# One softmax row sum for a unit's diagonal tiles and its last full pair, with seven probability buffers and six query blocks

## The edit

A unit's steps are divided into segments: pairs of full tiles, and as the last segment the last full pair with the four diagonal tiles (in the first unit of a group, the diagonal tiles alone). GpSimd adds each tile of a segment to the segment's first buffer, and TensorE sums a segment once, three steps after its last tile. A schedule made when the program is built gives each step one of seven probability buffers; ScalarE waits for the addition that read a buffer, or for the sum, before it writes there. The query blocks lie in six buffers of 512 queries, in place of two of 2048.

```diff
-    NPR = 5
+    NPR = 7
+    NQ = 6
...
+    def segments(j):
+        full, last = list(range(j * TT)), list(range(j * TT, (j + 1) * TT))
+        pairs = [full[k:k + 2] for k in range(0, len(full), 2)]
+        return pairs[:-1] + [pairs[-1] + last] if pairs else [last]
+
+    SEG = [[(g * NSTEP + S0[j] + kt) for kt in seg] for g in range(NG) for j in range(NB) for seg in segments(j)]
+    SEG_OF = {x: s for s, seg in enumerate(SEG) for x in seg}
+    ADD_OF = {}
+    for x in range(NX_STEP):
+        if x != SEG[SEG_OF[x]][0]:
+            ADD_OF[x] = len(ADD_OF)
+    SUM_AT = 3
+    BUF, HELD_BY, until = [], [], [(0, None)] * NPR
+    for x in range(NX_STEP):
+        slot = min(range(NPR), key=lambda s: until[s][0])
+        seg = SEG[SEG_OF[x]]
+        BUF.append(slot)
+        HELD_BY.append(until[slot][1])
+        until[slot] = (seg[-1] + SUM_AT + 1 if x == seg[0] else x + 3, x)
...
-        qs = [sb(f"q_stack{s}", [P, HG, T], F32R) for s in range(2)]
+        qs = [sb(f"q_stack{s}", [P, HG, BLK], F32R) for s in range(NQ)]
...
+            def load_q(sp, b):
+                g, j = divmod(b, NB)
                 src = [a[g * P:(g + 1) * P, j * BLK:(j + 1) * BLK].rearrange("(h d) t -> d h t", h=HG)
                        for a in (q_hi, q_hi, q_lo)]
                 for c in range(3):
-                    sp.dma_start(qs[par][c * HD:(c + 1) * HD, :, j * BLK:(j + 1) * BLK].bitcast(F32), src[c]
-                                 ).then_inc(q_ld[par][j], 16)
+                    sp.dma_start(qs[b % NQ][c * HD:(c + 1) * HD, :, :].bitcast(F32), src[c]
+                                 ).then_inc(q_ld[b % NQ], 16)
...
-                    if u is not None and u // NB + 2 < NG:
+                    if u is not None and u + NQ < NG * NB:
                         sp.wait_ge(qk_done, x * HG)
-                        load_q(sp, u // NB + 2, u % NB)
+                        load_q(sp, u + NQ)
...
-                def add_pair(x):
+                def add_tile(x):
                     g, j, kt, n = step(x)
                     col = max(kt - j * TT, 0) * P
+                    head = SEG[SEG_OF[x]][0]
                     pool.wait_ge(ex_done, (x + 1) * HG)
-                    pool.wait_ge(pv_done, x)
-                    even, odd = pr[(x - 1) % NPR], pr[x % NPR]
-                    nc.gpsimd.tensor_tensor(even[:, :, col:], even[:, :, col:], odd[:, :, col:], ALU.add)\
-                        .then_inc(pair_done, 1)
+                    if x == head + 1:
+                        pool.wait_ge(pv_done, head + 1)
+                    else:
+                        pool.wait_ge(tile_added, ADD_OF[x])
+                    acc, tile = pr[BUF[head]], pr[BUF[x]]
+                    nc.gpsimd.tensor_tensor(acc[:, :, col:], acc[:, :, col:], tile[:, :, col:], ALU.add)\
+                        .then_inc(tile_added, 1)
 
                 for x in range(END):
-                    if x % 2 == 1 and x < NX_STEP:
-                        add_pair(x)
+                    if x in ADD_OF:
+                        add_tile(x)
...
-                        if x >= NPR:
-
-                            act.wait_ge(sm_done, (x - NPR) // 2 + 1)
+                        before = HELD_BY[x]
+                        if before in ADD_OF:
+
+                            act.wait_ge(tile_added, ADD_OF[before] + 1)
+                            act.wait_ge(pv_done, before + 1)
+                        elif before is not None:
+
+                            act.wait_ge(sm_done, SEG_OF[before] + 1)
...
-                def total(x):
-                    g, j, kt, n = step(x)
-                    if kt == 0 and x > 0:
+                    side_by_side(o_ps, x, [vs[g % 2][:, kt, h * HD:(h + 1) * HD] for h in range(HG)],
+                                 kt == 0, kt == STEPS[j] - 1).then_inc(pv_done, 1)
+
+                def total(s):
+                    seg = SEG[s]
+                    g, j, kt, n = step(seg[0])
+                    if kt == 0 and s > 0:
                         pe.wait_ge(s_cp, g * NB + j)
 
-                    pe.wait_ge(pair_done, x // 2 + 1)
-                    side_by_side(s_ps, x, [ones[:]] * HG).then_inc(sm_done, 1)
+                    pe.wait_ge(tile_added, ADD_OF[seg[-1]] + 1)
+                    side_by_side(s_ps, seg[0], [ones[:]] * HG, kt == 0, unit_ended(seg[-1]) is not None)\
+                        .then_inc(sm_done, 1)
...
-                            if x % 2 == 0 and x >= 4:
-                                total(x - 4)
+                            s = SEG_OF.get(x - SUM_AT)
+                            if s is not None and SEG[s][-1] == x - SUM_AT:
+                                total(s)
```

More of the change, by code:

```diff
@@ L606, in attention @@
         s_ps = ctx.enter_context(nc.psum_tensor("s_ps", [P, BLK], F32))
-        q_ld = [[sem(f"q_loaded{s}{j}") for j in range(NB)] for s in range(2)]
+        q_ld = [sem(f"q_loaded{s}") for s in range(NQ)]
         kv_ld = [[sem(f"kv_loaded{s}{j}") for j in range(NB)] for s in range(2)]
@@ L621, in attention @@
         pv_done = sem("pv_done")
-        pair_done = sem("pair_added")
+        tile_added = sem("tile_added")
         sm_done = sem("sum_done")
@@ L629, in attention @@
         with nc.Block() as block:
-            def load_q(sp, g, j):
-                par = g % 2
+            def load_q(sp, b):
+                g, j = divmod(b, NB)
                 src = [a[g * P:(g + 1) * P, j * BLK:(j + 1) * BLK].rearrange("(h d) t -> d h t", h=HG)
@@ L651, in store_m @@
                 for h in range(HG):
-                    sp.dma_start(qs[g % 2][QK_ROWS:QK_ROWS + 1, h, j * BLK:(j + 1) * BLK].bitcast(F32),
+                    sp.dma_start(qs[(g * NB + j) % NQ][QK_ROWS:QK_ROWS + 1, h, :].bitcast(F32),
                                  m_row[j % 2][h * TT:(h + 1) * TT, :].bitcast(F32)).then_inc(m_ld[j], 16)
@@ L668, in _ @@
                 for j in range(NB):
-                    load_q(sp, 0, j)
+                    load_q(sp, j)
                     load_kv(sp, 0, j)
@@ L677, in _ @@
                         for j in range(NB):
-                            load_q(sp, 1, j)
+                            if NB + j < NQ:
+                                load_q(sp, NB + j)
                             load_kv(sp, 1, j)
@@ L743, in exponentials @@
                         act.wait_ge(qk_done, x * HG + h + 1)
-                        nc.scalar.activation(pr[x % NPR][:, h, col:], sT[(x * HG + h) % NS][:, col:],
+                        nc.scalar.activation(pr[BUF[x]][:, h, col:], sT[(x * HG + h) % NS][:, col:],
                                              ACT.Exp, scale=SCALE).then_inc(ex_done, 1)
@@ L763, in _ @@
                     if u is not None:
-                        act.wait_ge(sm_done, (x - 2) // 2)
+                        act.wait_ge(sm_done, SEG_OF[x - 3] + 1)
                         nc.scalar.activation(s_sb[u % 2][:], s_ps[:], ACT.Copy).then_inc(s_cp, 1)
@@ L838, in entry @@
                         pe.wait_ge(kv_ld[g % 2][j], (g // 2 + 1) * 64)
-                        pe.wait_ge(q_ld[g % 2][j], (g // 2 + 1) * 48)
+                        b = g * NB + j
+                        pe.wait_ge(q_ld[b % NQ], (b // NQ + 1) * 48)
                     w = BLK if c < j else max((r + 1) * P, 2 * P)
-                    q0 = j * BLK + r * P
-                    nc.tensor.matmul(dst[:, 0:w], qs[g % 2][0:QK_ROWS, h, q0:q0 + P],
+                    nc.tensor.matmul(dst[:, 0:w], qs[(g * NB + j) % NQ][0:QK_ROWS, h, r * P:(r + 1) * P],
                                      ks[g % 2][0:QK_ROWS, h, c * BLK:c * BLK + w], start=True, stop=True)\
@@ L856, in scores @@
                     last = nc.tensor.matmul(dst[:, col:], ks[g % 2][0:QK_ROWS + 1, h, kt * P:(kt + 1) * P],
-                                            qs[g % 2][0:QK_ROWS + 1, h, j * BLK + col:(j + 1) * BLK],
+                                            qs[(g * NB + j) % NQ][0:QK_ROWS + 1, h, col:],
                                             start=True, stop=True)
@@ L864, in scores, with side_by_side @@
                     last.then_inc(qk_done, 1)
-                def side_by_side(dst, x, lhs):
+                def side_by_side(dst, x, lhs, first, last):
                     g, j, kt, n = step(x)
@@ L869, in side_by_side @@
                     for h in range(HG):
-                        last = nc.tensor.matmul(dst[h * HD:(h + 1) * HD, col:], lhs[h], pr[x % NPR][:, h, col:],
-                                                start=(kt == 0), stop=(kt >= STEPS[j] - (1 if dst is o_ps else 2)))
-                    return last
+                        done = nc.tensor.matmul(dst[h * HD:(h + 1) * HD, col:], lhs[h], pr[BUF[x]][:, h, col:],
+                                                start=first, stop=last)
+                    return done
                 def weigh(x):
@@ L879, in weigh @@
                         pe.wait_ge(o_cp, g * NB + j)
```

(12 more changed lines are left out.)

## What the kernel has to compute

```python
xn = _layernorm(x, axis=-1)
scores = jnp.einsum('bhqd,bhkd->bhqk', q, k)          # q, k, v: projections of xn, 16 heads x 32
scores = jnp.where(causal, scores, -jnp.inf)
attn = jax.nn.softmax(scores / np.sqrt(HEAD_DIM), axis=-1)
ctx = jnp.einsum('bhqk,bhkd->bhqd', attn, v)
x = x + jnp.einsum('bsa,oa->bso', ctx, W_o) + b_o + ffn(xn)
```

## Where the time went without the edit

| | |
|---|---|
| time, median of 3 runs | 3542.84 us (3540.8 to 3545.89) |
| profiled execution: time, span | 3540.08 us, 3538.4 us |
| granted TensorE clock, mean | 0.989 |
| PE busy | 3451.3 us (98%) |
| DVE busy | 2304.0 us (65%) |
| ACT busy | 1740.3 us (49%) |
| POOL busy | 1580.4 us (45%) |
| DMA | 314.60 MB, mean 89 GB/s |

### One profiled run, no edit

The page is one execution under the profiler, slowest core; times in us unless marked ns, Lnnn a source line. Parts: engine busy times, 40 slices in busy tenths (PEclk is TensorE's granted clock), DMA queues, the critical chain, the costliest instruction groups (busy, mean ns, idle before and its releaser), DMA issues. The chain is left out here.

```text
span 3538.4 us, 52610 instructions
## 1 busy us (share of the span) xinstructions
PE 3451.3 (98%) x19536; PEld 2122.0 (60%) x19536; DVE 2304.0 (65%) x4925; ACT 1740.3 (49%) x3363; POOL 1580.4 (45%) x597
## 2 busy tenths in 40 slices
PE   7999999999998899999999999999999999999799
PEld 5887887887886454554545554554545555554387
DVE  6554554555454777777777777777787787787122
ACT  4333333333332256666656665666566566566511
POOL 1212111221213255565565565565565565565644
PEclk9999999999999799999999999999999999999899
DMA  5343244234324813313313313313313313300277
GB/s 158 111 134 90 90 126 119 84 101 128 105 84 114 153 40 73 82 40 72 82 40 72 82 40 73 81 40 72 82 40 72 82 40 72 73 10 10 75 249 267
DMA packets 219744, 314.60 MB, mean 89 GB/s; under 512 B 17632, under 2 KB 84192, under 8 KB 219488
## 3 DMA queue, kind: packets, MB, share of 16 engines
q1 hardware_dynamic: 211040, 294.46, 32.2%
q10 hardware_dynamic: 8448, 16.78, 1.3%
HBM read 176.43 MB, written 134.22 MB: 88 GB/s over the span
## 5 line engine op out<-in xcount | busy, mean ns | idle before, releaser
L744 ACT ACTIVATE probs<-scores_t 128x512 f32<-128x512 f32 (+3 forms) x2560 | 1228.7, 534 | 903.5 <-PE scores_t L856 451.1
L723 POOL TENSOR_TENSOR probs<-probs 128x2048 f32<-128x2048 f32 (+1 forms) x320 | 1184.2, 3701 | 916.2 <-ACT probs L744 916.2
L789 DVE TENSOR_REDUCE m_part<-scores 128x1 f32<-128x512 f32 x1536 | 954.6, 681 | 199.5 <-PE scores L842 194.8
L842 PE MATMUL scores<-k_stack,q_stack 96*128 96x512 f32 (+2 forms) x2560 | 1031.0, 407 | 27.9 <-DMA v_group<-v_all 18.5
L856 PE MATMUL scores_t<-q_stack,k_stack 97*128 97x512 f32 (+2 forms) x2560 | 1003.0, 397 | 7.8 <-DMA q_stack<-m_row 4.6
L856 PEld LDWEIGHTS scores_t<-q_stack,k_stack 97*128 97x128 f32 x2560 | 484.8, 190 | 552.0 <-ACT probs L744 279.9
L794 DVE CUSTOM_DVE_ANT_0 junk<-scores,tri 128x128 f32<-128x128 f32 (+3 forms) x1024 | 466.2, 489 | 275.7 <-PE scores L842 261.6
L870 PE MATMUL o_ps<-probs,v_group 128*32 128x512 f32 (+3 forms) x5120 | 601.4, 542 | 0.4 <-ACT probs L744 0.4
L842 PEld LDWEIGHTS scores<-k_stack,q_stack 96*128 96x128 f32 x2560 | 502.1, 197 | 101.2 <-DVE m_part L789 25.1
L210 POOL TENSOR_TENSOR x_block<-x_block,bias 128x512 f32<-128x512 f32 x68 | 137.5, 2050 | 626.9 <-DVE xn L328 626.9
L464 PE MATMUL ring<-a_hi,w_hi 128*128 128x512 f32 x768 | 304.7, 397 | 8.1 <-DVE f_out L438 3.0
(11 more groups left out here) (86 smaller groups left out, 3319.7 us busy)
## 6 DMA issues: line engine op xcount, KB each, us to landing
q_stack<-q_hi SPq DMA_DIRECT2D x128, 256.0 KB, 4.6
k_stack<-k_hi SPq DMA_DIRECT2D x128, 256.0 KB, 6.4
x_block<-in_x SPq DMA_DIRECT2D x17, 1024.0 KB, 6.5
q_hi<-st_hi SPq DMA_DIRECT2D x64, 256.0 KB, 2.6
q_lo<-st_lo SPq DMA_DIRECT2D x64, 256.0 KB, 3.3
k_hi<-st_hi SPq DMA_DIRECT2D x64, 256.0 KB, 3.4
k_lo<-st_lo SPq DMA_DIRECT2D x64, 256.0 KB, 4.3
v_all<-v_st SPq DMA_DIRECT2D x64, 256.0 KB, 2.3
```

Of the source, the lines that this page charges most:

```text
L723: nc.gpsimd.tensor_tensor(even[:, :, col:], even[:, :, col:], odd[:, :, col:], ALU.add)\
L744: nc.scalar.activation(pr[x % NPR][:, h, col:], sT[(x * HG + h) % NS][:, col:], ACT.Exp, scale=SCALE).then_inc(ex_done, 1)
L789: nc.vector.tensor_reduce(dst, mx[s][:], AX_X, ALU.max).then_inc(mx_freed, 1)
L842: nc.tensor.matmul(dst[:, 0:w], qs[g % 2][0:QK_ROWS, h, q0:q0 + P], ks[g % 2][0:QK_ROWS, h, c * BLK:c * BLK + w], start=True, stop=True)\
```

## Timing with the edit

Change in run time: -1.1%.

| | before | after |
|---|---|---|
| time, median (4 runs each) | 3544.36 us | 3504.59 us (3502.68 to 3514.44) |
| ratio | | 0.9894, 95% interval 0.9874 to 0.9915 |
| profiled execution: time, span | 3540.08, 3538.4 us | 3502.68, 3501.0 us |
| first to last score step of attention | 2150.8 us | 2107.4 us |
| one group of heads, groups 2 to 15, mean | 133.26 us | 130.46 us |

A forecast was written before the change was run, and what follows sets the result against it. TensorE was taken to bound the attention stage: from 3544 us before, 78 us of removed row sums come off and 10 us are given back for VectorE's waits, predicting 3475 us, range 3460 to 3502.

The forecast's parts named there:

- TensorE bounds the stage, and the sums that go are all on its path: Attention stage: row sums hold TensorE with nothing overlapping; 20 per group become 13, removing 48 full-width and 64 of 256 columns.
- A sum holds TensorE for 0.97 us, half that if narrow, 78 us in all: Attention's row sums on TensorE: 48 full ones at 0.97 us plus 64 narrow at an estimated 0.49 us, 78 us saved.
- VectorE will catch TensorE more often, 10 us given back: Attention's shorter steps: VectorE's reciprocals and maxima hold TensorE more often and three score buffers have less slack, costing 10 us.
- GpSimd has room, and seven buffers leave some steps of delay: Attention's additions: 27 per group for 20, about 31% more elements, fit GpSimd's 761 us of waiting; seven buffers absorb delay.
- The way to the other side, 2 us lost at each of 64 diagonals: Attention's diagonals: GpSimd falls behind, ScalarE or TensorE waits, 128 us lost, about 3593 us; slower by over 0.2%: chance 0.05.

## Review

### Why the forecast had the way right and the size wrong

Attention works on 16 groups of four heads; a group has four units (blocks of 512 queries) of 4, 8, 12 and 16 steps, one for each tile of 128 keys. The main cause of the outcome: TensorE was the engine that attention waited for, and the change took 7 of 20 row sums per group off it, which is worth 69 us; with the sums put back in pairs and the new buffers kept, the kernel took 3543.6 us, as before. Of the 69 us the kernel keeps 40 (3544.4 to 3504.6 us). About 22 us go back in two steps per group in which VectorE, and no longer TensorE, sets the pace, 2 us in one step of the last group, and 6 us at the end. The forecast was 3475 us, in a range of 3460 to 3502.

- *TensorE bounds the stage, and the sums that go are all on its path:* right for the sums. Wherever a wide sum went, its step got 0.85 to 0.87 us shorter, in each of the 14 inner groups.
- *A sum holds TensorE for 0.97 us, half that if narrow, 78 us in all:* too much by 9 us. It was read from the start of the sum to the start of what follows, but a step without a sum has such a stretch too: 0.99 us from the weighing to the next scores without a sum, 1.85 us with one. The difference, 0.86 us, is the price; half of that, 0.43 us, is what a narrow sum cost. The forecast could have had this from a step without a sum in the trace before.
- *VectorE will catch TensorE more often, 10 us given back:* the right mechanism and the step that failed most, since it measured 22 us. VectorE has to take the row maxima of four score tiles and invert a piece of the denominators (a reciprocal), 3.3 us from start to start, in the first step of the second unit of a group, where TensorE's step went from 3.28 to 2.42 us. The step behind it got 0.65 us longer. In the third unit VectorE is through with the same work 3.90 us after its first step begins, that step went from 3.84 to 2.99 us, and the one behind it got 0.75 us longer. 16 x 1.40 = 22 us. Cutting just these two pieces of reciprocal from 128 to 8 columns gave 12 us of it back (3492.8 us; by the groups, 130.46 to 129.49 us, it is 15.5 us). The 10 us were a guess over the whole stage; what was needed was to lay VectorE's work beside each step that loses a sum. The trace before had a sign of it: the 10 us for which VectorE held TensorE there were one wait of 0.72 us in each group, in the first step of the third unit. The fourth unit's first step lost 0.85 us as well, and gave nothing back; VectorE has no reciprocal there, but that this is the reason was not tested.
- *GpSimd has room, and seven buffers leave some steps of delay:* right for the sums and buffers of the inner groups. GpSimd did fall behind, and one output copy per group waited 1.1 us for its normalization. But with the normalization moved ahead of an addition, that wait was gone and the same step still took 3.82 us, since VectorE held it as long. Only with the reciprocals cut does it show (3.50 us with it, 3.09 us with the diagonal additions cut as well). In the last group, where TensorE has less to do, a sum waited 2.65 us for GpSimd's additions, and its step lost some 2 us.
- *Nothing was said of the end of attention:* there GpSimd's delay is on the path. TensorE's last sum came 1.4 us behind the last weighing before and 7.0 us after, and the stretch from the last score weights to the end grew from 206.2 to 212.5 us. With the two reciprocals cut it was 212.3 us, and with the diagonal additions cut to 8 columns as well 204.8 us.
- *The way to the other side, 2 us lost at each of 64 diagonals:* did not happen. Waits of ScalarE for an addition were 0.2 us at most, and TensorE waited for a sum's additions only in the two places just named.

With the two reciprocals and the diagonal additions cut the kernel took 3475.8 us, 64 us under the kernel before beside it (3539.8 us) and 66 us by the profiled spans, close to the 69 us of the sums alone. That the forecast names the same 3475 us is chance: its 78 us were 9 too many, and its 10 given back some 20 too few.

The page shows little of all this: TensorE's busy share is 98% before and 97% after. The Trainium skill ("Perfetto Trace Analysis", Identifying the Most-Contended Engine) holds that the busy share of matmuls is not a good measure of how near TensorE is to its limit, because they are pipelined. The trace agrees that it is not: from 1342 to 3207 us of the kernel after TensorE counts as busy for 1851.7 of 1865 us, though VectorE holds it in three steps of every group there. The wait that made a step 0.65 us longer shows in the row of its weight load (0.76 us).

### What to carry to other kernels

Price an instruction on the bounding engine by comparing a step that has it with a step that lacks it; a sum of 0.97 us by its starts was worth 0.86 us. Before shortening such an engine's steps, lay the next engine's work beside each step that gets shorter, not beside the stage: VectorE was busy for 78% of attention (1455 of 1865 us before), and yet it came late after two of the seven steps per group that lost a wide sum, in one of them with 3.3 us of work against 2.4 us. Two late producers of one step didn't add up here, so mending the one whose wait is longer in the list (1.09 against 0.35 us) brought nothing; and a delay that is hidden in the middle of a loop can come out at its end, where some 8 us of it did.

### What the runs showed of the hardware that was not expected

A piece of reciprocal is dear and most of it goes by columns: 938 ns for 128 columns and 192 ns for 8 in the same kernel, so about 6.2 ns a column (an estimate from these two widths), where a maximum over 512 columns takes 680 ns.

GpSimd's addition of 2048 columns took 4581 to 4585 ns on average in all kernels. The Trainium skill ("GPSIMD Engine Reference", Elementwise — side-by-side cycle accounting) gives 4497 ns for an fp32 addition of this size; the trace agrees within 2%.

The profiled execution of the kernel with the normalization moved differs from that of the kernel after most at the start of attention. Between the stages TensorE has little to do (in the kernel after it was busy for 4.7 of the 20 us from 1130 us on), its granted clock falls to 0.5 (0.50 from 1150 to 1180 us), the lower of its two levels (1.2 of 2.4 GHz), and how long it stays there varies. In the rows of a stretch (its length, the busy time of PE, PEld, DVE, ACT and POOL with counts, the granted clock, the DMA share and GB/s) the kernel after has a clock of 0.92 for 1190 to 1210 us:

```profile
1190.00:1210.00 20.00, 18.92 (x92) 9.88 (x84) 16.91 (x44) 6.43 (x16) 7.11 (x3) 0.92 0.47 99
```

In the profiled execution with the normalization moved it was 0.53 until 1222 us:

```profile
1190.00:1222.00 32.00, 31.81 (x112) 17.86 (x112) 23.21 (x59) 9.01 (x19) 7.45 (x4) 0.53 0.66 135
```

Its first group took 164.5 us in place of 158.4 us, while the groups behind it took the same 130.45 us as in the kernel after. For this reason the steps of the inner groups decide between kernels here, and not single times.
